# A language-model tower whose routed experts work on sequences in chunks of five and three instead of four and four

## The edit

The first chunk now has sequences 0 to 4 (144 blocks, 36 groups), routed after unit 5; the second has sequences 5 to 7 (112 blocks, 28 groups), routed after the remainder. GpSimd scatters the first chunk's 80 tiles beside units 6 and 7, 14 and 5 of them between the last square roots that it works out for the layer norms. Twelve of the first chunk's groups are placed in the remainder and the second routing (3, 2, 2, 1 and 4 at five places), where ScalarE copies their results out. The second bias no longer comes as a table in SBUF added by VectorE: GpSimd gathers the bias row of every block, VectorE spreads the rows out once per chunk, and one product a group puts the biases into PSUM, on which the second weights' products accumulate. The product that each group began with, whose result nothing reads, is gone. Buffers are laid out anew to fit.

```diff
-TH = SEQS * T // HALVES
+CHUNK = (5, 3)
+FIRST = (0, 5)
+TILES = SEQS * T
+TC = tuple(n * T for n in CHUNK)
+T0 = tuple(n * T for n in FIRST)
...
-BLOCKS = TH * P * TOP // P + EX
+BLOCKS = tuple(n * TOP + EX for n in TC)
 GROUP = 4
-GROUPS = BLOCKS // GROUP
+GROUPS = tuple(n // GROUP for n in BLOCKS)
+G0 = (0, GROUPS[0])
...
-        hbt = [ht[:, u // 2, 1, u % 2 * GROUP * P:(u % 2 + 1) * GROUP * P] for u in range(RING)]
-        moe_b2 = idx_all[:, :, :].rearrange("p a b -> p (a b)").bitcast(F32).rearrange("p (e d) -> p e d", d=D)
+        hbt_banks = [ht[:, 0, 1, :], hots[:, 1, :, :].rearrange("p k n -> p (k n)").bitcast(F32)]
+        hbt = [hbt_banks[u // 2][:, u % 2 * GROUP * P:(u % 2 + 1) * GROUP * P] for u in range(RING)]
+        of_group, in_group = sb("of_group", [P, P // GROUP]), sb("in_group", [P, GROUP])
+        b2_idx = [sb(f"b2_idx{k}", [P, 2 - k], I32) for k in range(HALVES)]
+        tail = idx_all[:, :, :].rearrange("p a b -> p (a b)").bitcast(F32)
+        b2_rows = [tail[:, 0:2 * D].rearrange("p (k d) -> p k d", d=D), tail[:, 2 * D:3 * D].rearrange("p (k d) -> p k d", d=D)]
...
+        AHEAD = (3, 2, 2, 1, 4)
+        N_AHEAD = sum(AHEAD)
+        EARLY_ROWS = (14, 5)
+
+        def ahead(stage):
+            return range(sum(AHEAD[:stage]), sum(AHEAD[:stage + 1]))
...
-            sp.wait_ge(pv_done, SEQS * SJ)
-            sp.dma_start(moe_b2.rearrange("p e d -> p (e d)"),
-                         bcast_rows(a["L1_ffn_b2"].rearrange("e d -> (e d)"), P)).then_inc(b2_loaded, 16)
...
+            def scatter(half, start, end):
+                for n in range(start, end):
+                    t, k = n // TOP, n % TOP
+                    pool.indirect_dma_start(
+                        out=xs_dram[half][:, :],
+                        out_offset=bass.IndirectOffsetOnAxis(ap=x_rows[half][:, k, t:t + 1], axis=0),
+                        in_=xn_all[:, T0[half] + t, :], in_offset=None).then_inc(scattered[half], 16)
+
             for n in range(len(ROOT_UNITS)):
                 for k, st in enumerate((stat, stat, stat, stat0)):
                     pool.wait_ge(var_ready, len(LN) * n + k + 1)
                     pool.tensor_tensor(st[:, 2, :], st[:, 1, :], neg_half[:, :], ALU.pow).then_inc(root_ready, 1)
-
-
+                    if n == len(ROOT_UNITS) - 1 and k < len(EARLY_ROWS):
+                        if k == 0:
+                            pool.wait_ge(rows_ready, 1)
+                            pool.wait_ge(xn_saved, CHUNK[0])
+                            pool.wait_ge(zero_stored, 16 * ZEROS)
+                        scatter(0, sum(EARLY_ROWS[:k]), sum(EARLY_ROWS[:k + 1]))
...
+            def bias_rows(half):
+                for k in range(2 - half):
+                    pool.indirect_dma_start(
+                        out=b2_rows[half][:, k, :], out_offset=None, in_=a["L1_ffn_b2"],
+                        in_offset=bass.IndirectOffsetOnAxis(ap=b2_idx[half][:, k:k + 1], axis=0)).then_inc(b2_loaded, 16)
+
+            scatter(0, sum(EARLY_ROWS), TOP * TC[0])
+            pool.wait_ge(pv_done, SEQS * SJ)
+            pool.wait_ge(b2_asked, 1)
+            bias_rows(0)
+            pool.wait_ge(b2_asked, 2)
+            bias_rows(1)
+            pool.wait_ge(rows_ready, 3)
+            pool.wait_ge(xn_saved, SEQS)
+            scatter(1, 0, TOP * TC[1])
...
+            def experts_ahead(stage):
+
+                for n in ahead(stage):
+                    hidden(0, Batch(None, n))
+                    if n >= 2:
+                        g = Batch(None, n - 2)
+                        act.wait_ge(yb_mm, g + 1)
+                        act.wait_ge(yb_stored[g.place()], g.landed(0))
+                        act.activation(yb[:, g.place(), :, :].rearrange("p j d -> p (j d)"), outp[0][:, 0:GROUP * D],
+                                       ACT.Copy).then_inc(yb_ready, 1)
...
+                if not front:
+                    act.wait_ge(expert_ready, 1)
+                    experts_ahead(0)
...
                 if back:
                     silu2(prev)
+                if not front:
+                    experts_ahead(1)
...
                     save_rows(prev)
+                if not front:
+                    experts_ahead(2)
...
+                if half:
+                    experts_ahead(3)
...
+            def biases(half, n, bank):
+                k, m = n * GROUP // P, n % (P // GROUP)
+                pe.matmul(bank[:, 0:GROUP * D], of_group[:, m:m + 1].to_broadcast([P, P]), b2_wide[half][:, k, :],
+                          start=True, stop=False, skip_group_check=True)
+
+            def second_layer(n, es, bank):
+                for j, e in enumerate(es):
+                    last = pe.matmul(bank[:, j * D:(j + 1) * D], hbt[n % RING][:, j * P:(j + 1) * P],
+                                     moe_w2[:, bass.ds(e, 1), :].rearrange("p a n -> p (a n)"), start=False, stop=True,
+                                     skip_group_check=True)
+                last.then_inc(yb_mm, 1)
+
+            def down_projection(half, g, es):
+                pe.wait_ge(yb_ready, G0[half] + g.n + (2 if half == 0 and g.n == N_AHEAD - 2 else 1))
+                biases(half, g.n, outp[g.n % 2])
+                pe.wait_ge(hb_ready, G0[half] + g.n + 1)
+                second_layer(g.n, es, outp[g.n % 2])
+
+            chosen = {}
+
+            def experts_ahead(stage):
+
+                if stage == 0:
+                    pe.wait_ge(expert_ready, 1)
+                    pe.wait_ge(moe_loaded, 16)
+                    pe.wait_ge(w1_cast, PARTS * (EX // STAGE_E))
+                    pe.wait_ge(d_done, SEQS * T)
+                for n in ahead(stage):
+                    g = Batch(None, n)
+                    chosen[n] = experts(pe, 0, g)
+                    up_projection(0, g, chosen[n])
+                    if n == 2:
+                        pe.wait_ge(b2_made, 1)
+                    if n >= 2:
+                        pe.wait_ge(yb_ready, n)
+                        biases(0, n - 2, outp[0])
+                        pe.wait_ge(hb_ready, n - 1)
+                        second_layer(n - 2, chosen[n - 2], outp[0])
...
-            for n in range(1, LAST):
+            for n in range(1, CHUNK[0] + 1):
                 unit(Group(None, n))
-            xt_there(Group(None, LAST), 0)
+            xt_there(Group(None, CHUNK[0] + 1), 0)
             route(0)
             pe.wait_ge(expert_ready, 1)
+            for n in range(CHUNK[0] + 1, LAST):
+                unit(Group(None, n))
             unit(Group(None, LAST), pre=False)
             unit(Group(None, SEQS), front=False, pre=False)
             route(1)
 
+            experts_ahead(4)
...
-                pe.matmul(trp[0][:, :], ones[:, :], moe_w1[:, 0, 0:GROUP, :].rearrange("p e n -> p (e n)"),
-                          start=True, stop=True)
...
+                if not front:
+                    bias_blocks(0)
...
-                if back and prev.n in (LAST - 2, LAST):
+                if back and prev.n in (CHUNK[0] - 1, LAST):
...
+            def bias_blocks(half):
+
+                dve.wait_ge(b2_loaded, 16 * (2 + half))
+                for k in range(2 - half):
+                    step(dve.tensor_tensor(b2_wide[half][:, k, :].rearrange("p (j d) -> p j d", d=D),
+                                           bc(b2_rows[half][:, k, :].unsqueeze(1), [P, GROUP, D]),
+                                           bc(in_group[:, :].unsqueeze(2), [P, GROUP, D]), ALU.mult))
+                dve.sem_inc(b2_made, 1)
...
+            bias_blocks(1)
             for half in range(HALVES):
                 def results(g):
                     u, o = g.place(), g.n % 2
-                    es = experts(dve, half, g)
-                    dve.wait_ge(yb_mm, g + (half * GROUPS + 1))
+                    dve.wait_ge(yb_mm, g + (G0[half] + 1))
 
                     dve.wait_ge(yb_stored[u], g.landed(half))
-                    for j, e in enumerate(es):
-                        last = dve.tensor_tensor(yb[:, u, j, :], outp[o][:, j * D:(j + 1) * D],
-                                                 moe_b2[:, bass.ds(e, 1), :].rearrange("p a n -> p (a n)"), ALU.add)
-                    last.then_inc(yb_ready, 1)
-
-                pipeline(dve, results)
+                    dve.tensor_copy(yb[:, u, :, :].rearrange("p j d -> p (j d)"), outp[o][:, 0:GROUP * D]).then_inc(yb_ready, 1)
+
+                pipeline(half, dve, results, 0 if half else N_AHEAD - 2)
```

More of the change, by code:

```diff
@@ L45 @@
 BN_EPS = 1e-5
-BLOCKS = TH * P * TOP // P + EX
+BLOCKS = tuple(n * TOP + EX for n in TC)
 GROUP = 4
-GROUPS = BLOCKS // GROUP
+GROUPS = tuple(n // GROUP for n in BLOCKS)
+G0 = (0, GROUPS[0])
 IN_RANGE = "an expert is a count of 1 to 64 first blocks at or before a block, less one"
 RING = 4
-SLOTS = BLOCKS * P
+SLOTS = tuple(n * P for n in BLOCKS)
+CUM = EX * (TC[0] + 1)
+LANES = SEQ + 32
 W65 = D + 1
@@ L172, in lm_tower @@
         moe_b1r = ysilu[0][0:EX, 512:512 + HID2]
```

(108 more changed lines are left out.)

214 lines of the change are left out of this document (112 added, 102 removed).

## What the kernel has to compute

```python
h = tanh(emb[x // 128, x % 128 joined] @ W.T + b)        # [8, 1024, 64]
h = h + attention(layernorm(h))
h = h + experts8(layernorm(h))                           # top 1 of 8
h = h + state_space(layernorm(h))                        # SiLU, 5 taps, SiLU, scan
out = h + experts64(layernorm(h))

def _L1_ffn_ref(x, Wr, br, W1, b1, W2, b2):              # experts64
    N_EXPERTS, TOP_K = (64, 2)
    logits = xf @ Wr + br
    topk_logits, topk_idx = jax.lax.top_k(logits, TOP_K)
    gates = jax.nn.softmax(topk_logits, axis=1)
    combine = jnp.zeros((T, E), xf.dtype).at[jnp.arange(T)[:, None], topk_idx].add(gates)
    out = jnp.zeros((T, W2.shape[-1]), xf.dtype)
    for e in range(E):
        h = jax.nn.relu(xf @ W1[e] + b1[e])
        y = h @ W2[e] + b2[e]
        out = out + combine[:, e:e + 1] * y
```

## The kernel as it stood

| | |
|---|---|
| time, median of 3 (range) | 888.28 us (887.36 to 890.94) |
| the profiled execution's own time | 889.47 us |
| its span | 887.4 us |
| TensorE matmul / weight load busy | 628.3 us (71%) / 379.0 us (43%) |
| VectorE busy | 563.7 us (64%) |
| ScalarE busy | 346.1 us (39%) |
| GpSimd busy | 296.3 us (33%) |
| mean granted clock of TensorE | 0.871 of full speed |
| largest entries of the chain that ended last | PE 29%, DVE 15%, POOL 14% of the span |

### One profiled run, no edit

The page is one execution under the profiler, slowest core; times in us unless marked ns, Lnnn a source line. Parts: engine busy times, 40 slices in busy tenths (PEclk is TensorE's granted clock), DMA queues, the critical chain, the costliest instruction groups (busy, mean ns, idle before and its releaser), DMA issues.

```text
span 887.4 us, 14094 instructions
## 1 busy us (share of the span) xinstructions
PE 628.3 (71%) x4094; PEld 379.0 (43%) x4094; DVE 563.7 (64%) x1545; ACT 346.1 (39%) x769; POOL 296.3 (33%) x297
## 2 busy tenths in 40 slices
PE   2659999898988999999945585423799799960000
PEld 1235363453553554635511252312687678750000
DVE  4557689889798888888889678678322212243111
ACT  1444836645556437355513421212244344420000
POOL 0100020110010100200100777600677677757774
PEclk9979999999999999999967798557799999995555
DMA  4981202002100000000000220100245356532211
GB/s 104 392 172 25 47 1 48 24 1 48 25 1 15 11 1 1 1 0 1 1 1 1 69 76 27 30 14 18 75 129 130 116 117 134 129 102 59 47 40 28
DMA packets 80891, 50.17 MB, mean 57 GB/s; under 512 B 54720, under 2 KB 73536, under 8 KB 79680
## 3 DMA queue, kind: packets, MB, share of 16 engines
q1 hardware_dynamic: 70768, 40.84, 17.6%
q0 software_dynamic: 8192, 8.40, 3.8%
q10 hardware_dynamic: 1872, 0.15, 0.2%
HBM read 17.87 MB, written 23.10 MB: 46 GB/s over the span
## 4 chain that ended last, share of the span: by engine, by line
PE 29%; DVE 15%; POOL 14%; issue 7%; ACT 3%; DMA 1%; DVEq 0%; POOLq 0%; ACTq 0%
POOL idx_all L514 7%; POOL xs_dram L502 7%; PE wide L824 6%; PE wide L724 5%; PE outp L971 4%; PE outp L755 3%; PE outp L813 2%; PE outp L867 1%; ACT xt L543 1%; PE trp L713 1%; PE trp L724 1%; PE wide L745 1%; PE trp L958 1%; DVE gst L1224 1%; DVE ht L1347 1%
## 5 line engine op out<-in xcount | busy, mean ns | idle before, releaser
L502 POOL DMA_INDIRECT xs_dram<-xn_all,x_rows x128 | 127.9, 1000 | 146.5 <-DVEq L1386 108.1
L492 POOL TENSOR_TENSOR stat<-stat,neg_half 128x8 f32<-128x8 f32 x24 | 39.3, 1637 | 361.3 <-DVEq L1092 361.3
L824 PE MATMUL wide<-ffn_wd,ht 128*128 128x512 f32 x256 | 119.1, 603 | 2.7 <-ACT ht L578 1.8
L1432 DVE TENSOR_TENSOR ering<-outp,idx_all 128x64 f32<-128x64 f32 x256 | 40.4, 218 | 125.3 <-PE outp L971 103.2
L681 ACT ACTIVATE ht<-wide,moe_b 128x128 f32<-128x128 f32 x256 | 73.2, 368 | 113.8 <-PE wide L724 111.7
L543 ACT ACTIVATE xt<-trp 128x512 f16<-128x512 f16 (+1 forms) x56 | 34.2, 654 | 153.3 <-PE trp L713 153.3
L724 PE MATMUL wide<-ering,moe_w 128*128 128x128 f16 x768 | 83.6, 232 | 0.2
L971 PE MATMUL outp<-moe_w,ht 128*128 x512 | 71.7, 285 | 9.2 <-DVEq L1422 8.5
L724 PEld LDWEIGHTS wide<-ering,moe_w 128*128 x768 | 66.4, 101 | 20.7 <-issue 2.5
L514 POOL DMA_INDIRECT idx_all<-ys_dram,y_rows x64 | 64.1, 1002 | 25.7 <-issue 19.2
L713 PE MATMUL trp<-ident,xs 128*128 128x128 f16 x384 | 31.2, 231 | 58.0 <-DVEq L1121 40.5
(11 more groups left out here) (217 smaller groups left out, 1146.0 us busy)
## 6 DMA issues: line engine op xcount, KB each, us to landing
xs_dram<-xn_all SPq DMA_DIRECT2D x8, 1024.0 KB, 10.8
ys_dram<-ering SPq DMA_DIRECT2D x64, 128.0 KB
idx_all<-idx_dram SPq DMA_DIRECT2D x8, 512.0 KB, 5.2
h_all<-in_L_ffn_W SPq DMA_DIRECT2D x8, 256.0 KB, 4.3
w_stage<-in_L_ffn_W SPq DMA_DIRECT2D x8, 256.0 KB, 5.4
xs_dram<-xn_all,x_rows POOLq DMA_INDIRECT x128
idx_all<-in_L_ffn_b SPq DMA_DIRECT2D x1, 2048.0 KB
out<-h_all SPq DMA_DIRECT2D x8, 256.0 KB, 2.6
```

What stands on the lines that cost most here:

```text
L502: pool.indirect_dma_start(out=xs_dram[half][:, :], out_offset=bass.IndirectOffsetOnAxis(ap=x_rows[half][:, k, t:t + 1], axis=0), in_=xn_al ...
L824: last = pe.matmul(wide[t % 4][:, :], ht[:, parity(q), c, t * P:(t + 1) * P], ffn_wd[:, c, :, :].rearrange("p d e -> p (d e)"), start=(c = ...
```

## On the chip

Faster: a run takes 2.6% less time than it did.

The changed kernel takes 865.45 us (median of 4, 863.60 to 866.51) against 888.50 us; the ratio is 0.9735, 95% interval 0.9708 to 0.9761. The profiled execution has a span of 864.7 us.

The account below looks back on a forecast made before the run. GpSimd's indirect transfers were taken to set the end from the last routing on, with TensorE deciding when the first gathers start. 888 - 17 for that stretch + 5 for the early groups' delay = 876 us, range 863 to 889.

Parts of the forecast that it names:

- the chain: After the last routing: GpSimd's indirect transfers set the end, 176 instead of 192; 246 us where 263 stood, 17 us less.
- a group's pace: First chunk's remaining 24 groups on TensorE: the bias product adds about 0.44 us, giving 2.8 us a group, 68 us.
- the remainder: Last sequence's remainder and routing: twelve early groups, some 48 us against 43 us idle, hold up later steps by 5 us.
- the routings: Routing 24 tiles instead of 32 takes some 8 us from a 32 us stage; routing 40 earlier gives these back.

## Review

### Why the time fell more than forecast

**The main cause.** The time fell from 888.5 to 865.45 us because GpSimd's one queue of indirect transfers, 1.25 to 1.31 us apart, sets the end of this kernel, and after the last routing it now has 176 transfers instead of 192 and waits once for stores, 5.5 us, where it waited twice, 9.9 us in all. From the first late scatter to the end of the span it was 262.8 us (624.6 to 887.4) and is 237.9 us (626.8 to 864.7). Two parts of the change are needed together for that. With chunks of five and three but none of the first chunk's groups worked on in the last sequence's remainder or between the last routing's products (only four behind them) the kernel took 884.0 us: GpSimd had its 48 scatters done and then waited 25.4 us for TensorE's stores. With the early groups but chunks of four and four it took 887.5 us, no difference from before: TensorE was done early and waited 30.6 us for 64 scatters. The split shortens GpSimd's part, and the early groups shorten TensorE's by as much; either alone leaves the other engine as the limit.

The Trainium skill's page "Perfetto Trace Analysis", section "What "DMA-bound" means", says that a kernel can be bound on the issuing engine's track being solid with DMA slices, whose profiled time is the making of descriptors and not the movement of data. The trace agrees: from 794 to 854 us GpSimd issues a gather every 1.28 us, 0.94 us of it busy as a rule and 0.30 us between with no wait for another engine, while the DMA engines' mean busy share is 0.19.

**Right: the chain.** The prediction took GpSimd's issue order as the bound, counted 176 transfers for 192, saw TensorE deciding when the first gathers start, the second chunk's groups hidden beside 80 gathers, and a tail of 10 us. These are in the trace: GpSimd waits for a store before the first gathers, never again after them (128 gathers in 161.6 us from first to last start, forecast 163), and the tail is 10.4 us. TensorE decides by about 4 us and not by 10: of the 5.5 us that GpSimd waits, 1.4 us would remain for the landing of the scatters, as they did with the weights held fixed, where TensorE was done early. The forecast was faster, 876 us with 863 to 889; 865.45 lies in it, near its lower end. Two terms of the sum were mis-sized. The first gathers came 65.9 us after the first late scatter and not 73, and the late scatters began 2.2 us later than before and not 5: together 9.9 of the 10.6 us by which the forecast was too slow.

**Wrong size: a group's pace.** A group was to take 2.8 us, 2.6 as before plus 0.44 for 256 fp32 columns of biases less the old product, so that the first gathers would start 73 us after the first late scatter. It takes 2.52 us, and they start after 65.9 us: 7 us. The step that failed is adding the product's array time to the pace. TensorE's stream of instructions sets the pace: for each two groups it loads their eight expert numbers (0.78 us in the median) and runs 32 instructions on registers, one for each product whose weights such a number picks, mostly 0.124 us apart, which makes 4.8 of 5.04 us. With fixed weights the stream has neither, and two groups took 3.99 us, the array's own work; with the bias product issued twice they took still 4.98, and with the product left out 5.01 and 5.34 where the granted clock was 1.00. A product of 0.49 us a group, and even a second one, goes into the array's gaps. The profile of before hid those gaps, as it shows TensorE busy for 29.7 of the 30 us from 760 to 790: twelve products of the first weights were shown as 1.56 us in one group and 1.05 in the next, and the array needs 0.67.

**Wrong size: the remainder.** The twelve early groups were to hold up the state-space and routing steps by 5 us, as 48 us of work at the low clock was set against 43 us of idle time. They held up nothing that shows: from the remainder's first transposes to the router's top values it took 31.1 us with them, 32.0 in the kernel before, and 31.9 in the changed kernel without them. TensorE's busy time in the remainder and the routing rose by 23 us (24.7 to 48.0), and not by 48. These rows of TensorE's timeline show why nothing was held up, before (L713 transposes ahead of the router):

```profile
584.80 1.01 PE L713 MATMUL trp<-ident,xs 128*128 128x128 f16 x8 [8.25 <-DVEq L1121]
```

and after (L964 the second weights of the last early group ahead of them, L779 the transposes):

```profile
590.32 1.00 PE L964 MATMUL outp<-moe_w,hots 128*128 x8
593.34 1.01 PE L779 MATMUL trp<-ident,xs 128*128 128x128 f16 x8 [2.02 <-DVEq L1244]
```

The transposes wait for VectorE in both, 8.25 us before and 2.02 us with the groups: the groups end before VectorE does. The groups also ran faster than was assumed, since the granted clock in the remainder is 0.70, with TensorE busy for 27.7 of 34 us, where it was 0.50 before, with 13.3 of 36; without the groups in it, it was 0.50 in the changed kernel too.

**Nearly right: the routings.** Routing 24 tiles instead of 32 was to save 8 us and routing 40 earlier to cost 8. From the first comparison of expert numbers to the rows the last routing takes 26.0 us instead of 32.3, the first one 40.0 instead of 32.4. With small shifts elsewhere the late scatters start 2.2 us later than before. That is within the spread from trace to trace: in the runs with the bias product left out, with it issued twice and with fixed weights, which also have the twelve early groups, they start between 621.7 and 627.1 us.

**What stays open.** The bias by a product was not tried against the table added on VectorE with chunks of five and three; what is shown is that with chunks of four and four it, the early groups and all else together are worth nothing measurable. Whether the scatters placed between the last square roots (14 and 5) matter was not tried. The loading of the expert numbers and the register instructions were left out together, so what each of them would cost by itself is not shown. The changed kernel with the bias product left out, with it issued twice and with fixed weights ran once each.

### What to carry to other kernels

Where two engines take turns in ending a stage, draw both chains before a change: shortening one alone gave 0.5% and 0.0% here, shortening both 2.6%. Before an added product is priced, look whether the engine's pace comes from its array or from its instruction stream; unequal durations of equal work in a "fully busy" stretch are a sign of the second, and the stream's own instructions, which no busy time counts, can be added up. Work put into a stage that waits for another engine cost that stage nothing here, as it ended before the awaited step, and the granted clock in that stage was higher with it (0.70 against 0.50).

### What the runs showed of the hardware

In the one run without the bias product TensorE was slower with less to do. The granted clock in the stage from 630 to 684 us was 0.72 instead of 1.00, a group took 2.98 us at the lower level instead of 2.52, and the single run of 869.7 us lies above all four of the changed kernel (863.6 to 866.5), though the profile shows TensorE busy for 52.98 of 54 us. The remaining 1.0 us is three idle times of 0.28 to 0.37 us between pairs of groups, all in stretches at the full level, after which the clock fell; with the product 0.2 us is left of the 54, and the clock stayed at 1.00. That the missing product is what lowered the clock is not shown by one run, and what the product that nothing reads did for the clock of the kernel before was not tried. The Trainium skill, "TensorE: Matmul & The Clock Gate", section "A second HAM failure mode: psum-queue depth-cycling", reports a kernel in which TensorE idles so briefly and often between groups of products that its clock swings between the two levels. This run agrees as far as it goes: stretches at either level alternate, with two groups in 5.97 us at the lower one (630.95 to 636.92), single groups of 1.6 to 1.9 us where the clock has just risen, and then two groups in 5.0 to 5.3 us with the short idle times.

Picking weights by numbers that are known only at run time has a price on TensorE's instruction stream. In the changed kernel it was one load of eight numbers for two groups, 0.65 to 0.93 us, and one register instruction for each of 32 products, mostly 0.124 us after the one before: together 4.8 us of the 5.04 that two groups took, where the array's own work was 3.99.
